# State-space layer and expert FFN: the last batch's FFN laid out with channels on partitions

## The diff under test

In the last batch's FFN the gates and ups come out with the expert's channels on partitions and time along the free axis, so nothing is turned; a quarter is now a pair of experts by 256 rows of time. The router weights, which now have to lie along time on all partitions, are turned to 8 partitions, written to HBM, and read back to all 128 partitions. The hidden and the down weights are split in a high and a low fp32r part, and the downs are three fp32r products. Both halves of the output end with the last pair. At the start of the kernel, the z sums (means and variances of x for the gate) move from before the first state to after the second, and what follows from them is moved with them.

```diff
+        down_hi = b_room[:, 0:NE * DI]...        # in the rows of B, as are down_lo and hid_hi
+        hid_lo = c_room[:, 0:NE * L]...          # in the rows of C, as is wt_rows
+        wt_turned = sb("wt_turned", [NE, L])
+        wt_hbm = nc.dram_tensor("wt_hbm", (NE, L), fp32).ap()
...
@@ sync
             store(2)
+            sp_.wait_ge(wt_read, 1)
+            sp_.dma_start(wt_hbm, wt_turned[:, :]).then_inc(wt_out, 16)
+            sp_.wait_ge(wt_out, 16)
...
+            for k in range(2):
+                some = slice(k * NE // 2, (k + 1) * NE // 2)
+                sp_.dma_start(wt_rows[:, some, :].rearrange("p e t -> p (e t)"),
+                              wt_hbm[some, :].rearrange("e t -> (e t)").partition_broadcast(P)).then_inc(wt_ld[k], 16)
@@ gpsimd
+            def low_downs(q):
+                some = slice(q * PAIR, (q + 1) * PAIR)
+                gp.wait_ge(dhi_ready, q + 1)
+                gp.tensor_tensor(down_lo[:, some, :], down_sb[:, some, :], down_hi[:, some, :].bitcast(fp32), ALU.subtract)\
+                  .then_inc(dlo_ready, 1)
...
-            z_inv_std()
             for n in range(FIRST, LEAD):
                 state_input(0, n)
+            z_inv_std()
             body(0)
...
             body(3)
+            gp.wait_ge(ld_down, 16)
+            for q in range(NQ - 1):
+                low_downs(q)
             inv_std(B - 1)
+            low_downs(NQ - 1)
@@ scalar
             hidden_out(last_b - 1, 2)
+            act.wait_ge(dbu_ready, NS * B)
+            act.wait_ge(ld_down, 16)
+            for q in range(NQ):
+                some = slice(q * PAIR, (q + 1) * PAIR)
+                act.activation(down_hi[:, some, :], down_sb[:, some, :], ACT.Copy).then_inc(dhi_ready, 1)
             hidden_out(last_b - 1, 3)
...
             for q in range(NQ):
-                act.wait_ge(tail_full, tail_count(f"t{q}"))
-                act.activation(hid_t[:, q, :], tail_turns[q][:, :], ACT.Copy).then_inc(hidt_ready, 1)
+                some = slice(q * PAIR, (q + 1) * PAIR)
+                act.wait_ge(hid_ready, q + 1)
+                act.activation(hid_hi[:, some, :], hid_rows(q), ACT.Copy).then_inc(hhi_ready, 1)
@@ vector
+            def gate_times_up(q):
                 dve.wait_ge(gs_ready, q + 1)
                 dve.wait_ge(tail_full, tail_count(f"u{q}"))
-                weighed(tail_ups[q], q).then_inc(hid_ready, 1)
+                dve.tensor_tensor(gs[:, q, :], gs[:, q, :], tail_ups[q][:, :], ALU.mult).then_inc(gu_ready, 1)
+
+            def hidden_direct(q):
+                some = slice(q * PAIR, (q + 1) * PAIR)
+                dve.wait_ge(wt_ld[q * PAIR // (NE // 2)], 16)
+                dve.wait_ge(gu_ready, q + 1)
+                dve.tensor_tensor(hid_rows(q), by_pair(gs, q), wt_rows[:, some, :], ALU.mult).then_inc(hid_ready, 1)
+
+            def hidden_low(q):
+                some = slice(q * PAIR, (q + 1) * PAIR)
+                dve.wait_ge(hhi_ready, q + 1)
+                dve.tensor_tensor(hid_lo[:, some, :], hid_rows(q), hid_hi[:, some, :].bitcast(fp32), ALU.subtract)\
+                   .then_inc(hlo_ready, 1)
...
                         if n == 1:
+                            z_sums()
+                        if n == 3:
                             z_shift()
...
-            z_sums()
             dve.wait_ge(w_read[0], 2)
...
-            for q in range(NQ):
-                hidden_direct(q)
+            dve.wait_ge(tail_full, tail_count("wt"))
+            dve.tensor_copy(wt_turned[:, :], tail_wt[0:NE, 0:L]).then_inc(wt_read, 1)
+            gate_times_up(0)
+            gate_times_up(1)
+            hidden_direct(0)
+            hidden_direct(1)
+            hidden_low(0)
+            gate_times_up(2)
+            hidden_low(1)
+            hidden_direct(2)
+            gate_times_up(3)
+            hidden_direct(3)
+            hidden_low(2)
+            hidden_low(3)
@@ tensor
+            def tail_pair(q, what):
+                dst = halves((tail_ups if what else tail_gates)[q][:, :])
+                for k in range(PAIR):
+                    e = q * PAIR + k
+                    for c in range(EC):
+                        hi, lo = whi[:, c, what, e, :], wlo[:, c, what, e, :]
+                        pe.matmul(dst[:, k, :], hi, xhi[:, c, :], start=(c == 0), stop=False)
+                        pe.matmul(dst[:, k, :], hi, xlo[:, c, :], start=False, stop=False)
+                        last = pe.matmul(dst[:, k, :], lo, xhi[:, c, :], start=False, stop=(c == EC - 1))
+                last.then_inc(tail_full, 1)
+
+            def tail_downs(q):
+                pe.wait_ge(dlo_ready, q + 1)
+                pe.wait_ge(hhi_ready, q + 1)
+                for t in range(TC):
+                    for e in range(q * PAIR, (q + 1) * PAIR):
+                        rows = hid_hi[:, e, t * P:(t + 1) * P]
+                        pe.matmul(tail_sums[t][:, 0:DI], rows, down_hi[:, e, :], start=(e == 0), stop=False)
+                        pe.matmul(tail_sums[t][:, 0:DI], rows, down_lo[:, e, :], start=False, stop=False)
+                pe.wait_ge(hlo_ready, q + 1)
+                for t in range(TC):
+                    for e in range(q * PAIR, (q + 1) * PAIR):
+                        last = pe.matmul(tail_sums[t][:, 0:DI], hid_lo[:, e, t * P:(t + 1) * P], down_hi[:, e, :],
+                                         start=False, stop=(e == NE - 1))
+                    if q == NQ - 1:
+                        last.then_inc(tail_full, 1)
-            tail_quarter(0, 0)
-            tail_quarter(1, 0)
-            tail_quarter(0, 1)
...
+            tail_pair(0, 0)
+            tail_pair(1, 0)
+            pe.wait_ge(w_ready, B)
...
+            for t in range(TC):
+                last = pe.transpose(tail_wt[0:NE, t * P:(t + 1) * P], wt[:, t, :], ident)
+            last.then_inc(tail_full, 1)
+            tail_pair(2, 0)
+            tail_pair(3, 0)
+            tail_pair(0, 1)
+            tail_pair(1, 1)
+            pe.wait_ge(wt_read, 1)
+            tail_pair(2, 1)
             pe.wait_ge(sc_done, 1)
...
+            tail_pair(3, 1)
+            pe.wait_ge(gs_ready, 2)
+            for q in range(NQ):
+                tail_downs(q)
```

More of the change, by code:

```diff
@@ L168, in mamba_moe_program @@
         xn = sb("xn", [P, TC, DI])
+        b_room = b_rows[:, :, :, :].rearrange("p k n l -> p (k n l)")
+        c_room = c_rows[:, :, :, :].rearrange("p k n l -> p (k n l)")
+        down_hi = b_room[:, 0:NE * DI].rearrange("p (e x) -> p e x", e=NE).bitcast(fp32r)
+        down_lo = b_room[:, NE * DI:2 * NE * DI].rearrange("p (e x) -> p e x", e=NE).bitcast(fp32r)
+        hid_hi = b_room[:, 2 * NE * DI:3 * NE * DI].rearrange("p (e t) -> p e t", e=NE).bitcast(fp32r)
+        hid_lo = c_room[:, 0:NE * L].rearrange("p (e t) -> p e t", e=NE).bitcast(fp32r)
+        wt_rows = c_room[:, NE * L:2 * NE * L].rearrange("p (e t) -> p e t", e=NE)
+        wt_turned = sb("wt_turned", [NE, L])
+        wt_hbm = nc.dram_tensor("wt_hbm", (NE, L), fp32).ap()
         xhi = ctx_hi[:, :, :].rearrange("p b t -> p (b t)")[:, 0:EC * L].rearrange("p (c l) -> p c l", c=EC)
@@ L210, in mamba_moe_program @@
                                                              sem("esc_ready"), sem("w_ready"))
-        gs_ready, hid_ready, hidt_ready = sem("gs_ready"), sem("hid_ready"), sem("hidt_ready")
+        gs_ready, hid_ready = sem("gs_ready"), sem("hid_ready")
         fve_ready, fshift_ready, eps_ready = sem("fve_ready"), sem("fshift_ready"), sem("eps_ready")
         tail_full, sc_done = sem("tail_full"), sem("sc_done")
+        wt_read, wt_out, wt_ld = sem("wt_read"), sem("wt_out"), [sem("wt_ld0"), sem("wt_ld1")]
+        dhi_ready, dlo_ready = sem("dhi_ready"), sem("dlo_ready")
+        gu_ready, hhi_ready, hlo_ready = sem("gu_ready"), sem("hhi_ready"), sem("hlo_ready")
         out_ready, out_stored = sem("out_ready"), sem("out_stored")
@@ L229, in mamba_moe_program @@
         tail_gates = [wb[0], wb[2], dab[2], dab[0]]
[L230 to L233, removed]
+        tail_ups = [dab[1], yb, wb[1], hps]
+        tail_wt = wb[1]
+        tail_sums = [wb[0], wb[2]]
+        TAIL = ["xn0", "xn1", "sc", "g0", "g1", "wt", "g2", "g3", "u0", "u1", "u2", "u3", "s0", "s1"]
+        PAIR = NE // NQ
         def tail_count(name):
@@ L249, in by_expert, with by_pair, hid_rows @@
             return t[:, q, :].rearrange("p (e f) -> p e f", e=QE)
+        def by_pair(t, q):
+            return t[:, q, :].rearrange("p (e t) -> p e t", e=PAIR)
+        def hid_rows(q):
+            return by_pair(hid_t, q)
         def weights_of(q):
@@ L322, in _ @@
             store(2)
+            sp_.wait_ge(wt_read, 1)
+            sp_.dma_start(wt_hbm, wt_turned[:, :]).then_inc(wt_out, 16)
+            sp_.wait_ge(wt_out, 16)
+            sp_.wait_ge(chp_ready, pool_before(B - 1, NS))
+            sp_.wait_ge(chd_ready, dve_before(B - 1, NS))
+            for k in range(2):
+                some = slice(k * NE // 2, (k + 1) * NE // 2)
```

(26 more changed lines are left out.)

## The computation

```python
# x: (B=4, L=256, D=256), ctx: (4, 256, 128), all fp32
x = x + tanh(g_xattn) * mamba(ctx, layernorm(x))   # 256 channels, 16 states, scan along L; gated by silu(z)
# FFN, on each of the 4*256 rows:
xn = layernorm(x)
w = top2(softmax(xn @ router_w))     # softmax, best 2 of 8 experts, normalised to sum 1, others 0
h_e = silu(xn @ gate_e) * (xn @ up_e)              # 8 experts, each 256 -> 128
x = x + tanh(g_ffn) * sum_e w_e * (h_e @ down_e)   # each 128 -> 256
```

## Baseline

| | |
|---|---|
| time, median of 3 runs (lowest to highest) | 193.97 us (193.96 to 195.02) |
| the profiled execution: own time / span | 194.77 us / 192.6 us |
| busy: TensorE, VectorE, ScalarE, GpSimd | 83%, 79%, 62%, 69% |
| TensorE's granted clock, mean | 0.947 |
| z sums on VectorE, first start to end | 14.78 to 16.03 us |
| last VectorE add | 190.04 to 190.52 us |
| ScalarE idle before the last turned quarter of batch 2 is copied | 3.00 us, to 162.75 |
| router scores on TensorE | 169.08 to 170.13 us |

### Profiler output for the unedited kernel

One profiled execution on the slowest core, in us unless ns is written; L12 is line 12 of the kernel. 1 busy time (PEld: TensorE's weight loads), 2 busy tenths in 40 slices (PEclk: granted clock), 3 DMA queues, 4 the chain that ended last, 5 costly groups with the idle time before them and its releaser, 6 DMA issues.

```text
span 192.6 us, 2779 instructions
## 1 busy us (share of the span) xinstructions
PE 159.1 (83%) x904; PEld 133.3 (69%) x904; DVE 151.8 (79%) x300; ACT 118.6 (62%) x241; POOL 133.3 (69%) x127
## 2 busy tenths in 40 slices
PE   7689959497607986997589889987896999989994
PEld 7658856376407965886478668866775888778883
DVE  0589994997999799899978889999699897364411
ACT  3359479989695548955855597594739942361320
POOL 1164798499996999994999999999999730200000
PEclk9999999855965799999999999999999999999999
DMA  5912999289865004410502560000010000010000
GB/s 156 310 44 104 367 442 412 110 334 429 339 219 216 3 0 204 187 49 17 201 0 80 196 218 0 2 2 3 0 54 0 3 0 0 0 54 0 3 22 32
DMA packets 6797, 23.18 MB, mean 120 GB/s; under 512 B 1144, under 2 KB 4096, under 8 KB 4736
## 3 DMA queue, kind: packets, MB, share of 16 engines
q1 hardware_dynamic: 5168, 21.69, 29.1%
q10 hardware_dynamic: 1616, 1.33, 2.2%
HBM read 21.84 MB, written 1.18 MB: 119 GB/s over the span
## 4 chain that ended last, share of the span: by engine, by line
PE 34%; DVE 28%; ACT 16%; POOL 10%; issue 8%; DMA 3%; DVEq 0%; SPq 0%; POOLq 0%
PE wb L1074 7%; PE yb L958 6%; POOL dbu L356 4%; DVE hps L670 4%; POOL ch L366 4%; PE wb L1013 4%; ACT dab L481 4%; DVE conv_h L670 3%; PE wb L1015 3%; PE wb L1014 3%; DVE raw_gs L807 3%; DVE ch L702 3%; DMA conv_h<-in_conv_w_t 3%; DVE dab L680 3%; ACT L582 2%
## 5 line engine op out<-in xcount | busy, mean ns | idle before, releaser
L356 POOL TENSOR_TENSOR dbu<-du,b_rows 128x512 f32<-128x512 f32 x62 | 78.0, 1280 | 2.6 <-DMA b_rows<-bc_hbm 2.3
L481 ACT ACTIVATE dab<-delta,a_neg 128x255 f32<-128x255 f32 x96 | 41.0, 464 | 27.8 <-DVE conv_h L670 15.9
L958 PE MATMUL yb<-consts_sb,ch 128*128 128x128 f32 x256 | 39.9, 293 | 5.7 <-DVE ch L702 4.5
L958 PEld LDWEIGHTS yb<-consts_sb,ch 128*128 128x128 f32 x256 | 33.0, 151 | 12.5 <-DVE ch L702 5.7
L366 POOL TENSOR_TENSOR ch<-conv_h,c_rows 128x512 f32<-128x512 f32 x25 | 32.1, 1283 | 5.3 <-PE yb L958 2.9
L670 DVE TENSOR_TENSOR_SCAN conv_h<-dab,dbu 128x512 f32<-128x512 f32 x25 | 29.8, 1205 | 0.0
L670 DVE TENSOR_TENSOR_SCAN hps<-dab,dbu 128x512 f32<-128x512 f32 x23 | 28.1, 1223 | 1.8 <-ACT dab L481 0.5
L1013 PE MATMUL wb<-whi,ctx_hi 128*128 128x512 f32 x56 | 24.1, 430 | 4.1 <-ACT raw_gs L534 3.4
L1074 PE MATMUL wb<-down_sb,raw_gs 128*128 128x256 f32 x112 | 26.3, 380 | 0.3 <-DVE raw_gs L807 0.3
L1074 PEld LDWEIGHTS wb<-down_sb,raw_gs 128*128 128x128 f32 x112 | 20.3, 190 | 2.8 <-DVE raw_gs L807 0.5
L1015 PE MATMUL wb<-whi,ctx_lo 128*128 128x512 f32 x56 | 22.0, 393 | 0.0
(11 more groups left out here) (150 smaller groups left out, 267.3 us busy)
## 6 DMA issues: line engine op xcount, KB each, us to landing
b_rows<-bc_hbm SPq DMA_DIRECT2D x7, 1024.0 KB, 5.0
c_rows<-bc_hbm SPq DMA_DIRECT2D x7, 1024.0 KB, 4.7
raw_gs<-in_w_gate_up SPq DMA_DIRECT2D x1, 2048.0 KB, 12.7
x_sb<-in_x ACTq DMA_DIRECT2D x1, 1024.0 KB, 8.4
down_sb<-in_w_down SPq DMA_DIRECT2D x1, 1024.0 KB, 16.5
out<-x_sb SPq DMA_DIRECT2D x3, 256.0 KB, 2.1
conv_h<-in_conv_w_t SPq DMA_DIRECT2D x1, 512.0 KB, 5.4
b_rows<-bc_hbm SPq DMA_DIRECT2D x1, 512.0 KB, 7.1
```

What stands on the lines that cost most here:

```text
L356: gp.tensor_tensor(halves(dbu[:, g % RING, :]), du[:, b % 2, :, :], row_of(b_rows, b, n), ALU.mult)\
L481: last = act.activation(dst[:, c, 1:L], delta[:, b, c, 1:L], ACT.Exp, scale=a_neg[:, c, n:n + 1])
L958: return pe.matmul(yb[:, o:o + P], src[:, c, t * P:(t + 1) * P], ident, start=start, stop=stop, is_transpose=True)
```

## A guess before measuring

TensorE was taken to bound the end, running without a gap from the router scores: 19.8 us falls to 17.3, 2.5 less; 0.4 given back leaves about 2.1 us net. Predicted 191.9 us, range 190.8 to 193.4.

## Measured

Change in run time: -0.82%.

| | before | after |
|---|---|---|
| median of 12 runs each (lowest to highest) | 193.99 us (193.62 to 195.31) | 192.69 us (191.85 to 193.97) |
| ratio after / before | | 0.9918 (95% interval 0.989 to 0.9946) |
| profiled execution: own time / span | 194.77 / 192.6 us | 192.39 / 190.2 us |
| busy: TensorE, VectorE, ScalarE, GpSimd | 83, 79, 62, 69% | 83, 82, 64, 72% |
| VectorE's first read of the scores to the end of the last add | 170.17 to 190.52: 20.35 us | 169.17 to 188.03: 18.86 us |

What follows compares the result with a forecast made beforehand.

Steps and rivals of the forecast that it cites:

- Gates and ups cost the same: Last batch's tail on TensorE: 48 matmuls of 512 columns (11.1 us) become 96 fp32r of 256 (11.4 us); weights' turn about 0.2.
- The turns are saved: Last batch's tail on TensorE: four turns of the hidden at 0.44 us each, 1.8 us before, are no longer needed.
- The downs fall from 6.9 to 5.7 us by three fp32r products: Last batch's tail on TensorE: 32 fp32 downs (6.9 us) become 48 fp32r downs of 256 columns (5.7 us).
- few tenths of waiting: End of the tail: the last quarter's downs wait a few tenths; with both final adds at the end, together 0.4 us.
- The trip of the router weights: Weights leave at about 174, return from HBM between 179.5 and 181 us; TensorE's last up ends near 181.7, hiding it.
- The two late adds and the last waits: End of the tail: both final adds now stand at the end and the last quarter's downs wait; together 0.4 us lost.
- Moving the z sums is worth nothing: Kernel start: sums leave the path to the first state (up to 0.8 us) but fall between first states; counted as nothing.
- The copies of the down weights fit in idle time: ScalarE's four copies fit in its 3 us gap before the last turn of batch 2; GpSimd is idle then.

## Review

### Why the prediction was right, and where its sum was not

The forecast was 191.9 us with a range of 190.8 to 193.4; 192.69 us was measured, 1.3 us less than before where 2.1 was forecast. The time is in the range because the range was wide enough: the gain was a good third smaller than forecast, and at 0.8% it fell in the class within 1%, which had been given 0.41, and not in the class of over 1%, which had 0.52. The gain itself came by the mechanism that the prediction named. **The main cause of the gain is that the last batch's hidden is no longer turned.** TensorE sets the end there and has no gap, so each of its microseconds counts: with only the four turns left out of the old kernel, its tail (first read of the scores to the end of the last add) fell from 20.35 to 18.59 us and its time by 1.4 us, from 193.93 to 192.56 us. The whole change brings 1.5 us in the tail (18.86 us) and 1.3 us in time.

- *Gates and ups cost the same* (11.1 us before, 11.4 after, and 0.2 for turning the weights). Right: from the scores' end to the first down the changed kernel takes 11.6 us. The matmuls of 256 columns came 0.118 us apart, those of 512 columns before 0.231.
- *The turns are saved, 1.8 us.* Right, as above.
- *The downs fall from 6.9 to 5.7 us by three fp32r products.* The matmuls did as counted, but the stage took 6.4 us: 0.45 us went in two gaps before parts of the third pair of experts, and 0.25 in starting anew after each wait. The prediction had placed its few tenths of waiting before the last pair, where none was. With the downs put back to fp32 and all their copies and subtractions gone, TensorE ran them without a gap in 6.9 us, the tail was 0.5 us longer (0.14 of it from slower gates and ups in that execution), and the time was the same within the noise (192.37 against 192.49 us). Less that 0.14, the fp32 tail was 0.8 us longer than those of two executions in which VectorE had not waited for the router weights: of the 1.3 us that the split saves in matmuls, the late adds took 0.4 and the trip most of the rest. On why fp32 is dear, the Trainium skill ("FP8 and Floating Point Precision", TensorE Precision Notes) says that true fp32 goes through the array in four passes. The traces agree nearly: the 16 fp32 downs stand in the records as 32 entries of 0.217 us, 0.434 for each down, against 0.118 for one fp32r product of the same shape, 3.7 times as much. Three products at 0.354 thus save only a fifth, and that fifth has to carry a copy and a subtraction for each pair.
- *The trip of the router weights (to HBM and back to all partitions) is hidden, as it ends before the last up.* This is the step that failed. The whole was to land 9.4 to 10.9 us after the end of the scores. It came in two halves, the first after 10.1 us, at 179.22, the second after about 11.4, near 180.5. Both were ahead of the last up's end at 180.77 us, the first by 1.5 us. But the mark to meet was not TensorE's last up. It was VectorE, which was ready for the first weighing at 178.74 us and had nine passes in a row to make, from there to the low part of the third pair (179.25 to 185.14 us). It waited 0.5 us, and the delay went on through all nine to the place where TensorE stood. With the store and the spread left out, the tail was 0.5 us shorter than in an execution of the changed kernel beside it (18.20 against 18.71 us), and the time was 191.8 against 192.49 us, a difference that the times alone do not resolve. An execution whose store happened to land after 1.3 us instead of 2.5 had the same short tail (18.26 us).
- *The two late adds and the last waits give back 0.4 us together.* Too small, and the term that was mis-sized: the waits gave back 0.7 and the adds 0.4, 1.1 us in all. With the last pair's matmuls in the order of the output rows, the 0.4 of the adds went away in the trace. That both stores are issued together costs at most 0.1 us: 2.2 us from the last add to the end, 2.1 before.
- *Moving the z sums is worth nothing.* Right: with the sums put back alone, the time is 192.39 against 192.49 us. With the move the product behind the softplus starts 0.7 us earlier, and the 1.2 us of sums then stand between the second and the third state of the same engine, which has no idle time there; by its next wait for ScalarE, near 32 us, nothing of the 0.7 us is left.
- *The copies of the down weights fit in idle time.* Right: ScalarE's idle time before the last turned quarter of batch 2 shrank from 3.00 to 0.92 us, and nothing behind it moved.

The sum in the trace: 1.76 for the turns and 1.27 on the downs, less 0.22 for the weights' turn and 0.25 for the smaller matmuls, less 0.7 of gaps and 0.4 for the adds, makes 1.5 us. What is not settled is the last 0.2 to 0.4 us between tail and time: in the run without the turns the time gained 0.4 us less than the tail did, and the executions differ among themselves by more than that before the tail begins (its first read of the scores lay between 169.1 and 171.1 us).

### What to carry to other kernels

When TensorE runs without a gap to the end, first take out the work that computes nothing: the turns were worth their full length in the tail (1.76 us) and 1.4 us of time, while cheaper arithmetic that hands new passes to another engine was worth about a quarter of what its matmuls save, or nothing. Data that makes a detour through memory has to be back when its first reader is ready, and not when the engine at the end of the chain is; count back from the end through every pass in between. Work moved behind the first step of an engine that is full from there to its next wait is only moved.

### What the runs showed of the hardware

The store of 8 KB to HBM, from its issue to the issue of the spread that waits for it, took 2.5 us in the changed kernel's run and 2.2, 1.3, 2.1 and 2.2 us in four others, where 32 KB stores of the same kind had taken a median of 1.5 us. The Trainium skill ("DMA: Bandwidth & Descriptors", Anatomy of one DMA — SWDGE (gpsimd) path) puts the fixed part of a DMA issued through GpSimd at about 2.0 us, most of it the wait until the last byte is confirmed. The stores here went out on SyncE's hardware queue, and their times lie around that figure. Between the shortest and the longest of them lie 1.2 us, twice what the whole trip cost the kernel. The spread of the first half of the weights (512 KB to 128 partitions) took 3.9 us, and the second, issued 0.4 us later, 4.8 us.

TensorE's matmuls of 256 columns behind the weights' turn came 0.118 us apart in four executions with the new layout and 0.120 in two others, though the granted clock is shown as full (1.00) in that stretch of all six. Why is not known; over 70 of them it makes 0.14 us, enough to blur a comparison of two tails that differ by a few tenths.
